# Attention in beats of one score and one row product, projections in quarters, the norm a sequence ahead

## The edit

A sequence becomes 64 beats. A beat is one score product, one row product (two in one beat of each group), in each group's second beat of a slot the value products, and what `FILL` lists for it: transposes, or quarters a to d of a projection (three matmuls each). ScalarE, VectorE and the banks follow with fixed lags in beats. The maxima are turned in the eleventh beat of a group. The statistics and the normalising of sequence b + 2 are done while sequence b is worked on, those of sequence 1 ahead of the loop, and the transposes T of the next sequence go into the first group. The attention result gets five slots, so that group 0's is written while the last sequence's is still read; for that the loop is unrolled by two. `h_full` moves to the MLP's own buffers. The bodies that `beat` replaces, `slot`, `finish` and `norm_ahead`, are left out below.

```diff
--- before
+++ after
-FILL = {(0, 0): ["VT"], (0, 1): ["Q3"], (1, 0): ["O0", "T0"], (1, 1): ["O1", "T1"], (1, 2): ["O2", "T2"], (1, 3): ["O3", "T3"],
-        (2, 0): ["K"], (2, 1): ["Q0"], (2, 2): ["Q1"], (3, 0): ["V"], (3, 1): ["Q2"]}
-AHEAD = 4
-ROWS_IN_SLOT = [5, 5, 2]
+BEATS = HKV * TT * R
+FILL = {
+    (0, 0): ("VT", "", "", "Q3abcd"),
+    (0, 1): ("T0", "", "", ""),
+    (0, 2): ("T1", "", "T2", ""),
+    (0, 3): ("", "", "T3", "O0ab"),
+    (1, 0): ("", "O0c", "O0d Ka", ""),
+    (1, 1): ("Kb", "", "Kcd", "O1abc"),
+    (1, 2): ("O1d", "", "Q0ab", "Q0c"),
+    (1, 3): ("", "", "", "Q0d O2a"),
+    (2, 0): ("", "", "O2b", "O2c"),
+    (2, 1): ("O2d", "", "O3a", "O3b"),
+    (2, 2): ("", "O3c", "", "O3d Q1a"),
+    (2, 3): ("", "", "Q1bc", "Q1d Q2a"),
+    (3, 0): ("", "", "", "Q2bc"),
+    (3, 1): ("", "", "Q2d", ""),
+    (3, 2): ("Va", "Vb", "", "Vc"),
+    (3, 3): ("", "Vd", "", ""),
+}
+GROUP = TT * R
+PV_BEAT = 1
+PV_COPY = 2
+SUM_AT = (1, 1)
+LN_AT = (2, 0)
+INVERT_AT = (2, 0)
+REFINE_AT = (2, 2)
+RECIP_AT = (2, 2)
+DIVIDE_AT = (2, 3)
+HIGH_AT = (3, 0)
+LOW_AT = (3, 3)
+TURN_BEAT = 10
+TWO_ROWS = 6
+ACT_LAG, DVE_LAG, COPY_LAG, TURN_LAG = 1, 2, 2, 3
+STATS_AT = (40, 41, 43, 44)
+MOMENTS_AT = 47
+EPS_AT = 47
+SHIFT_AT = 52
+NORM_AT = (54, 55, 59, 63)
+COND_AT = 2
+RESID_AFTER = {0: (0,), 1: (1,), 2: (2, 3)}
 TAKER = {"T": "dve", "V": "act", "K": "dve", "Q": "dve", "O": "dve"}
-def fill(g, kt, has_last, has_next):
-    return [n for n in FILL.get((g, kt), [])
-            if (has_last or n[0] != "O") and (has_next or n not in ("K", "Q0", "Q1", "Q2", "V"))]
...
+def ended(n, has_last, has_next):
+    return [name for name, quarters in fill(n, has_last, has_next)
+            if name == "VT" or name[0] == "T" or KD - 1 in quarters]
...
+def row_items():
+    items, at = [[] for _ in range(GROUP)], TURN_BEAT + 1
+    for i in range(ROWS + 1):
+        beat = at % GROUP
+        items[beat].append((2 if at < GROUP else 1, i))
+        if not (beat == TWO_ROWS and len(items[beat]) == 1):
+            at += 1
+    return items
+ROW_ITEMS = row_items()
+AHEAD = sum(1 for beat in ROW_ITEMS for ahead, _ in beat if ahead == 2)
...
-        attn = [sb(st, f"attn{i}", [P, HKV, N], f32r) for i in range(2)]
+        attn = [sb(st, f"attn{i}", [P, HKV + 1, N], f32r) for i in range(2)]
...
+        def attn_slot(odd, g):
+            return HKV if odd and g == 0 else g
...
             before()
-            sequence(0, False, True)
-            with eng.Fori(1, B - 1) as b:
-                sequence(b, True, True)
-            sequence(B - 1, True, False)
+            sequence(0, False, True, odd=False)
+            with eng.Fori(1, B - 2, 2) as b:
+                sequence(b, True, True, odd=True)
+                sequence(b + 1, True, True, odd=False)
+            sequence(B - 1, True, False, odd=True)
...
-                def sequence(b, has_last, has_next, is_second_last=False):
+                def sequence(b, has_last, has_next, odd=None, is_second_last=False):
                     u = seq_units(b, has_last, has_next)
                     if has_last:
                         sp.wait_ge(keys_scored, exps_no(b, 0, 0))
                         stack_k(HKV - 1)
                     stack_q(u, 3)
-                    if has_last:
-                        store_x1(b - 1)
                     if has_next:
-                        sp.wait_ge(proj_taken["dve"], u.taken("K"))
-                        stack_k(0)
-                        stack_k(1)
-                        stack_q(u, 0)
-                        stack_q(u, 1)
-                    if has_last:
-                        sp.wait_ge(x1_stored, b * 16)
-                    load_resid(b)
-                    if has_next:
+                        sp.wait_ge(proj_ready, u.ready("T3"))
                         if is_second_last:
                             load_x(x1_dram, 0)
                         else:
                             load_x(x, b + 2)
-                        sp.wait_ge(keys_scored, exps_no(b, HKV - 1, 0))
+                        sp.wait_ge(proj_taken["dve"], u.taken("K"))
+                        stack_k(0)
+                        stack_q(u, 0)
+                        sp.wait_ge(keys_scored, exps_no(b, 2, 0))
+                        stack_k(1)
+                        stack_q(u, 1)
+                    if has_last:
+                        store_x1(b - 1)
+                        sp.wait_ge(x1_stored, b * 16)
+                    load_resid(b)
+                    if has_next:
+                        sp.wait_ge(keys_scored, exps_no(b, 3, 0))
                         stack_k(2)
                         stack_q(u, 2)
...
+                    rstd_of(1)
+                def sequence(b, has_last, has_next, odd):
                     u = seq_units(b, has_last, has_next)
                     for g in range(HKV):
-                        by_pool = has_next or g < HKV - 1
-                        if (has_last or g > 0) and by_pool:
-                            pool.wait_ge(sums_ready, group_no(b, g))
-                        for kt in range(TT):
-                            if (g, kt) == (0, 2):
-                                rstd_of(b + 1)
-                            if kt > 0 and by_pool:
+                        if has_next or g < HKV - 1:
+                            if has_last or g > 0:
+                                pool.wait_ge(sums_ready, group_no(b, g))
+                            for kt in range(1, TT):
                                 add_probs(b, g, kt)
-                            if g == 1 and has_last:
-                                add_resid(b - 1, kt, u)
+                        if has_next and g == HKV - 2:
+                            rstd_of(b + 2)
+                        if has_last:
+                            for tt in RESID_AFTER.get(g, ()):
+                                add_resid(b - 1, tt, u)
...
+                def beat(b, n, u, has_last, has_next, odd):
+                    g, (kt, r) = n // GROUP, divmod(n % GROUP, R)
                     prev = (b, g - 1) if g > 0 else (b - 1, HKV - 1) if has_last else None
                     first_group = (g == 1 and not has_last)
+                    after_turn = rowed(b, g + 1, has_next)
+                    exp(b, g, kt, r, has_last)
+                    if n % GROUP == TURN_BEAT and after_turn:
+                        max_high(*after_turn)
+                    if n % GROUP == TURN_BEAT + 1 and after_turn:
+                        stack_max(*after_turn)
+                    if prev and (kt, r) == (0, PV_COPY):
                         copy_pv(*prev, is_first=first_group)
+                    if prev and (kt, r) == LN_AT:
+                        log_sums(*prev, is_first=first_group)
+                    if prev and (kt, r) == INVERT_AT:
+                        invert(*prev)
+                    if prev and (kt, r) == HIGH_AT:
+                        if g == 2 and has_last:
                             act.wait_ge(proj_ready, u.ready("O3"))
+                        attn_high(*prev, odd)
+                    if n == COND_AT:
                         copy_cond(b + 1)
+                    if n == EPS_AT and has_next:
+                        add_eps(b + 2)
+                    if n == SHIFT_AT and has_next:
+                        shift_of(b + 2)
+                    if n in NORM_AT and has_next:
+                        norm(b + 2, NORM_AT.index(n))
+                    for name in ended(n - COPY_LAG, has_last, has_next):
+                        if name[0] == "T":
+                            h_high(b + 1, u, int(name[1]))
+                    for name in ended(n - ACT_LAG, has_last, has_next):
                         if name == "VT":
                             take_vt(b, u, has_last)
                         elif name == "V":
                             take_v(u)
+                        elif name[0] == "T" and has_next:
+                            modulate(b + 1, u, int(name[1]))
                         elif name[0] == "T":
+                            modulate(b + 1, u, int(name[1]), scale=SC2, shift=SH2)
                         elif name == "K":
                             k_high(b + 1, u)
                         elif name[0] == "Q":
                             q_high(b if name == "Q3" else b + 1, int(name[1]), u)
...
+                def beat(b, n, u, has_last, has_next, odd):
+                    g, (kt, r) = n // GROUP, divmod(n % GROUP, R)
+                    prev = (b, g - 1) if g > 0 else (b - 1, HKV - 1) if has_last else None
+                    if n == MOMENTS_AT and has_next:
+                        dve.wait_ge(stats_done, b * TT + 3 * TT)
+                    for row in rows_in(b, n, has_next):
+                        if row[2] < ROWS:
+                            row_max(*row)
+                    if n == MOMENTS_AT and has_next:
+                        moments(b + 2)
+                    if prev and (kt, r) == REFINE_AT:
```

(132 more changed lines are left out.)

218 lines of the change are left out of this document (70 added, 148 removed).

## The computation

```python
cond = silu(c) @ wc.T + bc
sh1, sc1, g1, sh2, sc2, g2 = split(cond, 6)
h = layernorm(x) * (1 + sc1) + sh1
q, k, v = h @ wq.T, h @ wk.T, h @ wv.T           # 16 heads, 4, 4
a = softmax(q @ k.T / sqrt(32))                   # per head, over 512 keys
x = x + g1 * ((a @ v) @ wo.T)
h = layernorm(x) * (1 + sc2) + sh2
x = x + g2 * (gelu(h @ w1.T + b1) @ w2.T + b2)
```

## Baseline

| | before |
|---|---|
| median of 3 runs | 1637.91 us |
| profiled execution, its time | 1639.16 us |
| its span | 1637.4 us |
| TensorE busy | 1519.6 us (93%) |
| VectorE busy | 811.8 us (50%) |
| ScalarE busy | 621.2 us (38%) |
| GpSimd busy | 573.6 us (35%) |
| mean granted clock of TensorE | 0.967 |
| scores of attention, first and last start | 94.6 and 861.4 us |

### One profiled run, no edit

The page is one execution under the profiler, slowest core; times in us unless marked ns, Lnnn a source line. Parts: engine busy times, 40 slices in busy tenths (PEclk is TensorE's granted clock), DMA queues, the critical chain, the costliest instruction groups (busy, mean ns, idle before and its releaser), DMA issues. The chain is left out here.

```text
span 1637.4 us, 21353 instructions
## 1 busy us (share of the span) xinstructions
PE 1519.6 (93%) x7013; PEld 1046.8 (64%) x7013; DVE 811.8 (50%) x1356; ACT 621.2 (38%) x1116; POOL 573.6 (35%) x222
## 2 busy tenths in 40 slices
PE   7789899898999989999877999999999999999996
PEld 4545464554655545455535888888888788888885
DVE  5377756666676666666654434242423324142412
ACT  5246555555556555555552231112111121112110
POOL 0036556566567557565561002020200202020202
PEclk9879999999999999999998999999999999999998
DMA  6221414023140412304023222020010102020100
GB/s 247 64 61 40 117 36 128 20 84 97 38 123 20 144 37 63 110 29 140 20 98 97 79 83 84 1 74 10 26 58 26 58 0 83 0 83 0 35 24 26
DMA packets 68280, 104.78 MB, mean 64 GB/s; under 512 B 10465, under 2 KB 19697, under 8 KB 68233
## 3 DMA queue, kind: packets, MB, share of 16 engines
q1 hardware_dynamic: 66192, 103.74, 20.8%
q10 hardware_dynamic: 2048, 0.53, 0.2%
HBM read 55.44 MB, written 16.81 MB: 44 GB/s over the span
## 5 line engine op out<-in xcount | busy, mean ns | idle before, releaser
L826 DVE TENSOR_REDUCE neg_max<-row_bank 128x1 f32<-128x512 f32 x512 | 345.6, 688 | 209.8 <-PE row_bank L1028 206.7
L1413 PE MATMUL acc<-w_t,hidden 128*128 128x512 f32 x1536 | 370.6, 390 | 7.7 <-DVE hidden L1330 7.7
L1403 PE MATMUL up<-h,w_t 128*128 128x512 f32 x1536 | 370.9, 391 | 0.0
L1413 PEld LDWEIGHTS acc<-w_t,hidden 128*128 128x128 f32 x1536 | 287.2, 188 | 69.8 <-DVE hidden L1330 10.7
L1403 PEld LDWEIGHTS up<-h,w_t 128*128 128x128 f32 x1536 | 287.4, 188 | 58.7
L705 ACT ACTIVATE probs<-key_bank 128x512 f32<-128x512 f32 x512 | 279.9, 594 | 109.7 <-PE key_bank L1041 101.3
L1328 DVE CAST hidden<-gelu_full 128x512 fp32r<-128x512 f32 x128 | 67.5, 527 | 443.2 <-ACT gelu_full L1274 441.6
L589 POOL TENSOR_TENSOR probs_sum<-probs_sum,probs 128x2048 f32<-128x2048 f32 x62 | 283.6, 4574 | 6.1 <-ACT probs L705 2.8
L1274 ACT ACTIVATE gelu_full<-up,bias_cols 128x512 f32<-128x512 f32 x128 | 88.3, 690 | 515.1 <-PE up L1403 515.1
L1028 PE MATMUL row_bank<-k_stack,q_stack 96*128 96x512 f32 x512 | 235.9, 463 | 23.4 <-DVE neg_max L826 15.4
L1041 PE MATMUL key_bank<-q_stack,k_stack 98*128 98x512 f32 x512 | 188.8, 439 | 44.6 <-ACT probs L705 24.0
(11 more groups left out here) (117 smaller groups left out, 1025.6 us busy)
## 6 DMA issues: line engine op xcount, KB each, us to landing
q_stack<-spare SPq DMA_DIRECT2D x384, 64.0 KB, 2.0
xa<-in_x_dram SPq DMA_DIRECT2D x8, 1024.0 KB, 9.8
resid<-in_x_dram SPq DMA_DIRECT2D x8, 1024.0 KB, 6.8
x_scratch<-resid SPq DMA_DIRECT2D x8, 1024.0 KB, 4.3
xa<-x_scratch SPq DMA_DIRECT2D x8, 1024.0 KB, 5.6
spare<-in_L_cond_w_dram SPq DMA_DIRECT2D x32, 256.0 KB, 3.0
resid<-x_scratch SPq DMA_DIRECT2D x8, 1024.0 KB, 6.8
out_dram<-y SPq DMA_DIRECT2D x8, 1024.0 KB, 4.2
```

The source lines that it names most:

```text
L826: nc.vector.tensor_reduce(out=neg_max[:, g % 2, i:i + 1], in_=row_bank[(g + i) % 2][:, :], op=ALU.max, axis=AX.X, negate=True).then_inc(ro ...
L1403: last = nc.tensor.matmul(up[j % 2][:, :], w1_t[i][:, kt, j * P:j * P + P], h[k][:, kt, :], start=(kt == 0 and n == 0), stop=(kt == KD - 1 ...
L1413: last = nc.tensor.matmul(acc[tt][:, :], hidden[j % 2][i][:, tt * P:tt * P + P], w2_t[k][:, j, :], start=(j == 0 and n == 0), stop=(j == N ...
```

## A guess before measuring

TensorE was taken to bound attention, with the MLP unchanged. Regaining 6.5 us a sequence over some seven and a half sequences, 49 us, less 3 us for the norm, gave 1638 - 46 = 1592 us, range 1566 to 1622 us.

## Measured

Run time went down by 3.6%.

| | before | after |
|---|---|---|
| median | 1638.7 us (1637.48 to 1644.13, 4 runs) | 1581.15 us (1580.28 to 1582.95, 4 runs) |
| ratio, 95% interval | 1 | 0.9644, 0.9620 to 0.9668 |
| profiled execution: its time, its span | 1639.16 us, 1637.4 us | 1580.28 us, 1578.5 us |
| TensorE busy | 1519.6 us | 1483.7 us |
| mean granted clock of TensorE | 0.967 | 0.973 |

The kernel is 57.6 us faster. The first score starts 2.6 us later, the eight sequences take 60.2 us less (from the first to the last score, 766.9 and 706.6 us), and 1 us comes at the change of phase, from the last score to the MLP's first product. The MLP takes what it took.

The account below looks back on a forecast made before the run.

Parts of the forecast that it names:

- TensorE sets the pace of attention: Attention phase, until about 885 us: TensorE sets the end, recorded busy 92.93 us of nearly 100 us a sequence, VectorE 66.13.
- its work stays: TensorE's work in one attention sequence: claimed unchanged, an estimated 86 us of products and transposes at this clock.
- half of the waits come back: Attention slots without a projection: of at most some 12 us of waits a sequence, 6.5 us regained over some seven and a half.
- nothing is added but the norm ahead of the loop: Ahead of the attention loop: the norm of sequence 1 is the only added work, at most 3 us.
- the earlier turn of the maxima: Maximum's row gets six beats in place of four, against 8.5 us in 500 us of idle time for its DMA.
- the other side: Beats without a quarter: TensorE waits 0.2 us more in 30 or so per sequence, giving 1686 us; chance of slower 0.10.

## Looking back

### Why the prediction was right, and where it missed

The kernel was forecast at 1592 us and measured at 1581.15 us: 57.6 us faster, where 46 us were expected.

**That TensorE sets the pace of attention, and that its work stays: right.** The two inner groups of a sequence went from 31.0 and 24.2 us to 23.9 and 21.7 us, against TensorE's own work of 23.8 and 21.7 us (an estimate from its timeline), and no idle time of its matmuls is recorded in them. The MLP did not move.

**That half of the waits come back, 6.5 us a sequence over 7.5 sequences: the mechanism held, the size was low.** The eight sequences gave 60.2 us, 7.5 us each. With the loop's turns taken away by writing the sequences out, they gave 74 us (766.9 to 692.9 us), 9.3 us each, of some 16 us above TensorE's own work in a sequence of 98.9 us. The prediction had reckoned with 12 us of waits and half of them back (half of 12 is 6 and not 6.5 us, which would have given 1596 us). This is the term that was mis-sized.

**That nothing is added but the norm ahead of the loop, at most 3 us: wrong in its first half.** The first score started 2.6 us later. But the fifth slot of the attention result made the loop turn every two sequences, and at both turns of that longer body instructions had to be loaded: TensorE stood for 5.4 and 2.6 us, and its granted clock there was 0.50. Written out without a loop, the changed kernel took 1562.86 us, 18 us less; the kernel before with only its loop doubled took 1652.26 us beside 1635.56 us. The traces show the transfers: no packet of instructions between 300 and 800 us before, 53 after. That a loop's turn by itself costs little is seen in the kernel before, whose matmuls idled 0.5 us where its loop of one sequence turned with nothing to load. The Trainium skill, page "Runtime: NRT & Kernel Launch", section "Instruction fetch mechanics", says that TensorE's instruction memory holds 2048 instructions and is refilled in blocks of 256 (16 KB), and that a taken branch whose target is not in the current two-page window has to wait for a fetch of the target. The trace agrees on the blocks and on a wait at the branch: the queue of 16 KB blocks moved 27 of them in 500 us with a body of two sequences, four of them around a turn. It does not agree on a window of two blocks: a body of one sequence, with some 900 matmuls and weight loads recorded in 100 us, is longer than 512 instructions, and in 500 us no block was moved for it; here the measurement decides.

**That the earlier turn of the maxima pays by giving the maximum's row more time on its way, where 8.5 us of DMA waits in 500 us were seen: too little.** With only the turn put back by two beats the kernel took 1625.94 us, 45 us more. At the starts of sequences the transfer of the maximum's row then goes out 2 us behind the 1 MB load of the residual and not ahead of it, and the idle time before scores rose from 20.9 to 26.2 us in 500 us. The larger part was elsewhere: TensorE waited 19.9 us more because the last row's maximum stood behind the division in VectorE's queue. The prediction looked at the transfer and not at the place in VectorE's order.

**That beats without a quarter would be paced by row maxima and exponentials (the other side): it did not come.** TensorE's matmuls waited 2.2 us for row maxima and 2.9 us for exponentials in 500 us. Groups 1 and 2 have 14 beats for which the table lists nothing and take no more than TensorE's own work. Groups 0 and 3 have 19; in the sequences that nothing else stretches they keep 2.7 us and 1.3 to 2.0 us above it, less than the 4.7 and 3.8 us before the change. A light beat holds 0.5 us of TensorE's work, but a beat with value products holds 1.5 us; that two banks carry the difference was not tested by itself. It is when the projections are made whole that the waits come: 1620.16 us, with the weight loads of scores waiting 73.4 us for exponentials in place of 42.9 us.

**The main cause.** TensorE no longer waits for VectorE's row maxima: the waits of its weight loads for them fell from 74.1 to 10.6 us in 500 us, because row products, scores and projection quarters now alternate in small even beats and the maxima are turned two beats earlier; with the rows bunched and the turn late they were back at 58.8 us. That order is worth some 75 us (1638.7 to 1562.86 us without a loop); the loop of two sequences takes 17 to 18 us of them back, and 57.6 us are left. No single part holds it. The changed kernel with its projections whole lost 39 us, with the maxima turned two beats later 45 us, and with the row products bunched besides another 42 us; by the ratios to the kernel before as measured beside each these are 45, 40 and 47 us. They add up to more than the gain, so they are not independent; that a burst anywhere uses up the slack of the two banks that the other parts need is the likely reason, and was not shown. How much belongs to the norm a sequence ahead, the transposes in the first group and the five slots stays open: with the transposes and the output projection back in the second group the kernel took 1667.88 us, but part of that came from the two banks' turnover in a layout made for the test; a better one was not tried. Nor was it tried whether the stand at a turn is made longer by the residual's load, which is under way at that moment.

### What to carry to other kernels

Where engines that work in program order are coupled by two buffers, look at how evenly each engine's work follows the others', and not only at its sum: write the order as a table of small equal beats, put short steps of each engine between long ones, and place the producer of a late wait ahead of the long steps of the same queue. Before a loop body is doubled, look whether the trace of the short loop has instruction transfers at all; if it has none, the doubling may end that, and the price is at the turn, a stand of 8 us each here. A test that puts one column of such a table back must carry along the lags and the order of the helpers, or it measures these.

### What the runs showed of the hardware

- A loop body of one sequence ran from 300 to 800 us, five sequences, without one instruction transfer, and TensorE idled 0.5 us at such a turn. With a body of two sequences blocks of instructions were loaded in the same 500 us (27 in the changed kernel, 26 in the old one with its loop doubled), with stands of TensorE of 5 to 8 us at the turns. Straight code over the same work was loaded too (19 blocks in 500 us), and no matmul had a wait put to issue at the starts of its sequences.
- The 8 KB transfer of the maximum's row has a median of 1.9 us to landing in the kernel written out, but with a 1 MB load issued 0.5 us behind it and the stacks in flight TensorE once waited 3.85 us for it, until 8 us after its issue. That the other transfers slowed it is likely and was not tested. The Trainium skill, page "DMA: Bandwidth & Descriptors", section "Queues, rings and completion order", puts the queues of SyncE and ScalarE on the same 16 engines; the trace agrees in so far as the changed kernel's long waits for that small transfer, 1.4 to 3.8 us, fall at the starts of sequences, where SyncE's large one is under way.
- In the 8 us that begin 3.6 us into a stand of 5.4 us TensorE was granted 0.50 of its clock; in the 92 us up to there, with no other wait over 0.7 us, it had 1.00.
